# A graph attention layer on one core: both source gathers at the head of TensorE's step, edge products and q at its end, with fewer signals

## The chip, the cores and the metric

One core of a Trainium2 chip runs the whole program. Times are device microseconds. The kernel before was run three times: 1643.61, 1643.82 and 1644.98 us, median 1643.82 us. One more execution was recorded by the hardware profiler; all rows below come from it.

## The reference, cut to what matters

6250 nodes with 64 features, 206250 edges sorted by destination, 4 heads of 16 features:

```python
Qh = (x @ Wq.T + bq).reshape(n, H, D)
Kh = (x @ Wk.T + bk).reshape(n, H, D)
Vh = (x @ Wv.T + bv).reshape(n, H, D)
Ee = (edge_attr @ We.T + be).reshape(-1, H, D)
score = (Kh[src] * Qh[dst] * (1.0 / np.sqrt(D)) * Ee).sum(-1)
score = jnp.exp(jnp.clip(score, -5.0, 5.0))
msg = Vh[src] * score[..., None]
wV = jax.ops.segment_sum(msg, dst, num_segments=n)
x = _layernorm(x + wV.reshape(n, H * D), axis=-1)
```

## The kernel before, in words

A first part projects all nodes to a table of k and v (f32) and a table of q (in three bf16 parts) in device memory. The middle part, nearly the whole time, goes over the edges. A tile is 128 edges; a group is eight tiles; there are 202 groups, the last with four tiles. Work on a group is a *step*; buffers rotate over four slots (slot = group mod 4), and four steps are called a *turn* below. A last part normalises the rows.

k and v of an edge's source come in two ways. For most tiles GpSimd issues an indirect DMA that gathers 128 rows of the table (`gather`, L293). For two tiles of each group in slots 0 to 2 and one in slot 3 (`PE_OF = (2, 2, 2, 1)`, groups 2 to 199) the row of x itself is gathered by TensorE: VectorE makes a one-hot matrix of the sources (`make_src_onehot`, L882), TensorE multiplies it with all of x, split in a high and a low part (`gather_x`, 14 matmuls, L744 and L745), VectorE selects the right one of seven candidates (`select_x`, L894 and L900), TensorE transposes the result (`turn_x`, L754), ScalarE copies it to SBUF (L847), TensorE projects it to k and v (`project`, L762 and L764), and ScalarE copies those into the group's kv buffer (L854). Both the one-hot and the bank of the gathered x have two buffers.

The other work of a group: TensorE makes the edge products (`multiply_edges`, L700 and L704) and fetches q with a one-hot of the destinations (`fetch_q`, L719); VectorE multiplies k with q (L931), then with the edge products (L937), sums over a head (L942), clips (L946); ScalarE takes exp (L844); VectorE multiplies with v (msg, L953); TensorE sums the messages of a group to a window of 64 nodes (`sum_messages`, L733); VectorE adds the sums to the accumulator (L913, L919). ScalarE also makes the two one-hots of the destinations: the transposed one from a square and a Relu (L807, L812), the other from eight squares, one for each tile (`square_distances`, L821), and a Relu (`make_onehot`, L832). SP issues the loads of a group four groups ahead (`load_next`).

The order of each engine is written out by hand in its own `step`, and the engines meet by semaphores alone. In step g TensorE gathers for group g+2, transposes and projects for g+1, sums messages of g-1, and makes edge products and q of g+1. VectorE does the scores of g, selects x of g+1 and g+2, and makes source one-hots of g+2 and g+3. ScalarE makes destination one-hots of g+2, exp of g, and the two copies for g+1. An engine runs its instructions in the order written; a wait holds all that stand behind it.

Of the kernel before, what the change touches and what calls it, by code (L numbers as in the profile page):

```python
# [14 lines left out]
P = 128  # L15
# [9 lines left out]
T = 8  # L25
# [4 lines left out]
SLOTS = 4  # L30
# [29 lines left out]
def gnn_kernel(nc, xT, x_nodes, x_blocks, w_kvq, We_t, be_row, src_tab, src_rows, src_cols, dst_tab,  # L60
               dst_rows, dst_first, attr, out):
    ctx = ExitStack()
    with ctx:
# [176 lines left out]
        ee_made = sem("ee_made")  # L240
# [22 lines left out]
        assert len(pass_sems) == 6 * SLOTS + 27  # L263
# [368 lines left out]
        with nc.Fori(0, passes) as this_pass:  # L632
            with nc.Block() as block:
                @block.sync
                def _(sp):
                    def load_next(g, i, slot):

                        sp.wait_ge(kv_gathered[slot], 16 * gathered(slot, i - 1))
                        sp.sem_inc(loads_begun, 1)
                        sp.dma_start(idx[:, slot, :], src_tab[ds(g, 1), :, :].rearrange("o p t -> (o p) t"))\  # L640
                          .then_inc(idx_loaded[slot], 16)
                        if not (isinstance(g, int) and g < PE_FROM + SLOTS):
                            sp.wait_ge(src_onehot_made, first_q(i - 1, slot) + PE_OF[slot])
                        sp.sem_inc(loads_begun, 1)
                        sp.wait_ge(ee_made, 2 * (g - SLOTS + 1))
                        sp.wait_ge(dst_squared, g - SLOTS + 1)
                        sp.wait_ge(qe_made, 2 * (g - SLOTS + 1))
                        sp.sem_inc(loads_begun, 1)
                        load_edges(sp, g, slot)
                        load_window(sp, g, slot)  # L650
                        load_sources(sp, g, i, slot)
# [39 lines left out]
                def _(pe):  # L691
                    def multiply_edges(g, i, slot):

                        n = pairs_of(g)
                        pe.wait_ge(attr_loaded[slot], 16 * (i + 1))
                        if not (isinstance(g, int) and g < 2):
                            pe.wait_ge(kqe_made, g - 1)
                        halves = [slice(half * W, (half + 1) * W) for half in range(2)]
                        for half in range(2):
                            pe.matmul(edge_ps[slot % 2][:, half, 0, 0:n, :], ones[halves[half], :],  # L700
                                      be_sb[halves[half], 0:n, :], start=True, stop=False)
                        for k in range(n):
                            for half in range(2):
                                mm = pe.matmul(edge_ps[slot % 2][:, half, 0, k, :],  # L704
                                               attr_sb[halves[half], slot, k * P:(k + 1) * P],
                                               we_sb[halves[half], :], start=False, stop=(k == n - 1))
                                if k == n - 1:
                                    mm.then_inc(ee_made, 1)

                    def fetch_q(g, i, slot):  # L710
# [4 lines left out]
                        for k in range(n):  # L715
                            for s in range(3):
                                for half in range(2):
# [4 lines left out]
                                    if k == n - 1 and s == 2:  # L722
                                        mm.then_inc(qe_made, 1)
# [33 lines left out]
                    def project(g, j):  # L757
# [5 lines left out]
                        for n, half in enumerate(halves):  # L763
                            pe.matmul(turn_sum[:, n, 3, :], xg_t_sb[half, :], w_half[half, :], start=False, stop=True)\  # L764
                              .then_inc(kv_projected, 1)

                    def step(g, i, j, odd):
# [3 lines left out]
                        for k in range(ahead)[0:1]:  # L771
                            gather_x(first_q(i, j + 2), parity_of(odd, j + 2, 0))
# [10 lines left out]
                        for k in range(ahead)[1:2]:  # L783
                            gather_x(first_q(i, j + 2) + 1, parity_of(odd, j + 2, 1))
# [15 lines left out]
                def _(act):  # L800
                    def make_onehot_t(g, i, slot):
# [8 lines left out]
                        if not (isinstance(g, int) and g < 2):  # L810
                            act.wait_ge(qe_made, 2 * (g - 1))
# [23 lines left out]
                    def step(g, i, j):  # L835
# [8 lines left out]
                        act.activation(p_ps[j % 2][:, 0:n], score_c[j % 2][:, 0:n], ACT.Exp).then_inc(exp_made, 1)  # L844
                        if turned:
                            act.wait_ge(x_turned, g - (PE_FROM - 2))
                            act.copy(xg_t_sb[:, :], turn_bank[:, 0, :]).then_inc(x_turned_kept, 1)  # L847
                        if ahead:
                            square_distances(g + 2, 0, T // 2)
                        if turned:  # L850
                            act.wait_ge(kv_projected, first_q(i, j + 1) + turned)
# [4 lines left out]
                        if ahead:  # L856
                            square_distances(g + 2, T // 2, T)
                            make_onehot(g + 2, slot2)
# [14 lines left out]
                def _(dve):  # L873
# [48 lines left out]
                    def step(g, i, j, odd):  # L922
# [7 lines left out]
                        dve.wait_ge(qe_made, 2 * (g + 1))  # L930
# [5 lines left out]
                        dve.wait_ge(ee_made, 2 * (g + 1))  # L936
# [11 lines left out]
                        if pe_tiles(g + 1, (j + 1) % SLOTS) == 2:  # L948
                            select_x(g + 1, i, j + 1, 1, odd)
                        if pe_tiles(g + 2, (j + 2) % SLOTS) == 2:  # L950
                            make_src_onehot(g + 2, i, j + 2, 1, odd)
# [6 lines left out]
                        if pe_tiles(g + 2, (j + 2) % SLOTS):  # L958
                            select_x(g + 2, i, j + 2, 0, odd)
                        if pe_tiles(g + 3, (j + 3) % SLOTS):  # L960
                            make_src_onehot(g + 3, i, j + 3, 0, odd)

                    dve.memset(xg_sb[:, :, 1, :], 0.0).then_inc(xg_padded, 1)
                    make_src_onehot(PE_FROM, 0, PE_FROM, 0, 0)
# [187 lines left out]
```

## Time and profile before

| | |
|---|---|
| median of the runs | 1643.82 us |
| the profiled execution | 1646.6 us, span of its instructions 1644.8 us |
| TensorE busy (matmuls) | 1569.9 us, 95% |
| VectorE busy | 1430.6 us, 87% |
| GpSimd busy (gathers and others) | 1219.0 us, 74%; issue of a DMA is not counted |
| ScalarE busy | 931.3 us, 57% |
| mean granted clock of TensorE | 0.976 |

Busy shares are means over the span. In a timeline, a row gives the start, the duration and, in square brackets, how long the engine stood idle before it and what released it. PE is TensorE's matmuls, PEld its weight loads, DVE VectorE, ACT ScalarE, POOL GpSimd.

### The profile page before, as it was taken

The numbers are of one execution on the slowest core, as the hardware profiler recorded it, in microseconds if no ns is written. First come the engines' busy times: TensorE is split into PE (matmuls) and PEld (weight loads), VectorE is DVE, ScalarE is ACT, GpSimd is POOL, SyncE is SP. The second block draws the span as 40 slices with busy tenths as digits, with TensorE's granted clock in tenths as the row PEclk, the third lists the DMA queues.
The fourth block names the chain that finished last, engine by engine and source line by source line (L and its number), as shares of the span: only waits on it lengthen the run. The fifth ranks groups of instructions, "written<-read, shape, count | busy, mean of one in ns | idle before, by whom it ended". The sixth has DMA issues, their size and how long they took to land. (4 is left out here: it accounts for less than half of the span.)

```text
span 1644.8 us, 58065 instructions
## 1 busy us (share of the span) xinstructions
PE 1569.9 (95%) x18046; PEld 1408.8 (86%) x18046; DVE 1430.6 (87%) x2542; ACT 931.3 (57%) x2857; POOL 1219.0 (74%) x1298
## 2 busy tenths in 40 slices
PE   6699999999999999999999999999999999999993
PEld 6598888889888888888888888888888888888883
DVE  6598998998898898889888989889888989988985
ACT  3555655656555655655655555555555565565562
POOL 6677777777777777777777777777777777777774
PEclk8799999999999999999999999999999999999995
DMA  9755555555555555545555555555555555555541
GB/s 300 176 144 142 146 141 140 148 139 138 139 148 140 137 142 145 140 135 150 140 137 144 144 139 138 143 140 142 140 143 142 142 136 140 148 140 136 148 115 61
DMA packets 197529, 236.36 MB, mean 144 GB/s; under 512 B 95864, under 2 KB 122592, under 8 KB 197312
## 3 DMA queue, kind: packets, MB, share of 16 engines
q1 hardware_dynamic: 156992, 152.99, 32.3%
q0 software_dynamic: 40512, 83.05, 21.0%
q8 instruction: 14, 0.23, 0.1%
q14 instruction: 11, 0.09, 0.0%
HBM read 228.46 MB, written 7.40 MB: 143 GB/s over the span
## 5 line engine op out<-in xcount | busy, mean ns | idle before, releaser
L293 POOL DMA_INDIRECT kv<-kv_table,idx x1266 | 1201.2, 949 | 395.0 <-issue 381.3
L744 PE MATMUL xg_bank<-x_hi,src_onehot 128*128 128x448 f32 x2422 | 903.0, 373 | 7.1 <-DVE src_onehot L882 0.7
L745 PE MATMUL xg_bank<-x_lo,src_onehot 128*128 128x448 f32 x2422 | 882.5, 364 | 0.0
L744 PEld LDWEIGHTS xg_bank<-x_hi,src_onehot 128*128 128x128 f32 x2422 | 454.4, 188 | 54.1 <-issue 12.0
L745 PEld LDWEIGHTS xg_bank<-x_lo,src_onehot 128*128 128x128 f32 x2422 | 454.9, 188 | 32.9
L821 ACT ACTIVATE distance<-iota_w,dst_neg 128x64 f32<-128x64 f32 x1612 | 428.8, 340 | 0.0
L882 DVE TENSOR_TENSOR src_onehot<-r_row,xg_bank 128x896 fp32r<-128x896 f32 x346 | 372.9, 1078 | 0.0
L894 DVE SCALAR_TENSOR_TENSOR x_sel<-iota_v,src_block,xg_bank 128x448 f32<-128x448 f32 x346 | 234.6, 678 | 60.1 <-PE xg_bank L745 53.3
L847 ACT COPY xg_t_sb<-turn_sum 128x128 f32<-128x128 f32 x198 | 52.8, 266 | 355.8 <-PE turn_sum L754 344.9
L900 DVE TENSOR_REDUCE xg_sb<-x_sel 128x64 f32<-128x448 f32 x346 | 214.5, 620 | 11.9
L931 DVE TENSOR_TENSOR kq<-kv,edge_ps 128x512 f32<-128x512 f32 x202 | 138.3, 685 | 91.9 <-DMA kv<-kv_table,idx 79.1
L704 PE MATMUL edge_ps<-we_sb,attr_sb 64*128 64x64 f32 x3224 | 216.0, 269 | 0.0
L704 PEld LDWEIGHTS edge_ps<-we_sb,attr_sb 64*128 64x128 f32 x3224 | 204.1, 190 | 1.7
L844 ACT ACTIVATE edge_ps<-edge_ps 128x32 f32<-128x32 f32 x202 | 36.7, 182 | 269.8 <-DVE edge_ps L946 261.3
L733 PEld LDWEIGHTS turn_sum<-onehot,msg 128*64 128x64 f32 x3224 | 112.1, 139 | 59.7 <-issue 52.9
L733 PE MATMUL turn_sum<-onehot,msg 128*64 128x64 f32 x3224 | 140.1, 230 | 14.4 <-DVE acc L919 14.4
L807 ACT ACTIVATE dst_square<-dst_row,minus_row 128x512 f32<-128x512 int32 x202 | 143.6, 711 | 16.4 <-PEq L326 16.4
L812 ACT ACTIVATE onehot_t<-dst_square 128x512 bf16<-128x512 f32 x202 | 127.3, 630 | 23.3 <-PE edge_ps L719 0.3
L953 DVE TENSOR_TENSOR msg<-kv,edge_ps 128x512 f32<-128x512 f32 x202 | 137.1, 679 | 3.6 <-ACT edge_ps L844 3.6
L942 DVE TENSOR_REDUCE edge_ps<-kqe 128x32 f32<-128x512 f32 x202 | 137.6, 681 | 0.1
L937 DVE TENSOR_TENSOR kqe<-kq,edge_ps 128x512 f32<-128x512 f32 x202 | 135.9, 673 | 0.1
L832 ACT ACTIVATE onehot<-distance 128x512 f32<-128x512 f32 x202 | 127.6, 632 | 10.4
(113 smaller groups left out, 963.9 us busy)
## 6 DMA issues: line engine op xcount, KB each, us to landing
attr_sb<-attr SPq DMA_DIRECT2D x201, 256.0 KB
dst_row<-dst_rows SPq DMA_DIRECT2D x402, 128.0 KB
kv<-kv_table,idx POOLq DMA_INDIRECT x1266
r_row<-r_table SPq DMA_DIRECT2D x148, 128.0 KB
q_win<-q_table SPq DMA_DIRECT2D x404, 24.0 KB
idx<-src_tab SPq DMA_DIRECT2D x206, 4.0 KB, 4.0
r_row<-r_table SPq DMA_DIRECT2D x50, 64.0 KB
kv_table<-kv_stage SPq DMA_DIRECT2D x7, 448.0 KB, 6.2
```

What stands on the lines that cost most here:

```text
L293: pool.indirect_dma_start(out=kv[:, slot, t, :], out_offset=None, in_=kv_table, in_offset=bass.IndirectOffsetOnAxis(ap=idx[:, slot, t:t + ...
L704: mm = pe.matmul(edge_ps[slot % 2][:, half, 0, k, :], attr_sb[halves[half], slot, k * P:(k + 1) * P], we_sb[halves[half], :], start=False, ...
L733: mm = pe.matmul(sum_ps[half, slot % 2, 0:W], msg[:, slot % 2, t, :], onehot[:, slot, t, :], start=(t < 2), stop=(t >= n - 2))
L744: pe.matmul(xg, src_onehot[:, parity, u, :], x_hi[:, u, :], start=(u == 0), stop=False)
L745: mm = pe.matmul(xg, src_onehot[:, parity, u, :], x_lo[:, u, :], start=False, stop=(u == U - 1))
L807: act.activation(dst_square[:, 0:n], dst_row[:, slot, 0:n], ACT.Square, bias=minus_row[:, ds(g, 1)]).then_inc(dst_squared, 1)
L821: made = act.activation(distance[:, t, :], iota_w[:, :], ACT.Square, bias=dst_neg[:, ds(g, 1), t:t + 1].rearrange("p o t -> p (o t)"))
L882: dve.tensor_tensor(src_onehot[:, parity, :, :], r_row[:, slot, k:k + 1, :].to_broadcast([P, U, P]), node_of[parity].unsqueeze(2).to_broad ...
L894: dve.scalar_tensor_tensor(out=x_sel[:, :, :].rearrange("p f v -> p (f v)"), in0=iota_v[:, :], scalar=src_block[:, ds(q, 1)], in1=bank(xg_ ...
L900: dve.tensor_reduce(xg_sb[:, j % 2, k, :], x_sel[:, :, :], AX_X, ALU.add).then_inc(x_summed, 1)
L931: dve.tensor_tensor(by_half(kq[:, 0:n, :]), by_half(kv[:, slot, 0:n, 0:F]), edge_pairs(slot, 1, n), ALU.mult).then_inc(kq_made, 1)
L942: dve.tensor_reduce(score[slot % 2][:, 0:n * H], kqe[:, 0:n, :].rearrange("p t (h d) -> p (t h) d", d=D), AX_X, ALU.add).then_inc(score_su ...
```

## The change

TensorE's step: both source gathers of group g+2 come first, then transpose, message sums, projection, edge products and q. Before, the second gather stood at the end of the step.

VectorE's step: it selects the first x of g+2 ahead of the messages, then makes the first source one-hot of g+3, selects the second x of g+2 and makes the second one-hot of g+3. Before, the second x of g+1 and the second one-hot of g+2 came ahead of the messages, and the first ones of g+2 and g+3 behind them.

ScalarE's step: all eight squares follow exp; then the copy of the transposed x, the Relu of the one-hot, the copy of k and v. Before: copy of the transposed x, four squares, copy of k and v, four squares, Relu.

Signals: the semaphore of the edge products is gone; q gives one increment in place of two, at its last matmul, which stands behind the edge products; the projection gives one increment in place of one for each tile.

```diff
@@ -642,9 +641,8 @@
                         if not (isinstance(g, int) and g < PE_FROM + SLOTS):
                             sp.wait_ge(src_onehot_made, first_q(i - 1, slot) + PE_OF[slot])
                         sp.sem_inc(loads_begun, 1)
-                        sp.wait_ge(ee_made, 2 * (g - SLOTS + 1))
                         sp.wait_ge(dst_squared, g - SLOTS + 1)
-                        sp.wait_ge(qe_made, 2 * (g - SLOTS + 1))
+                        sp.wait_ge(qe_made, g - SLOTS + 1)
                         sp.sem_inc(loads_begun, 1)
                         load_edges(sp, g, slot)
                         load_window(sp, g, slot)
@@ -701,11 +699,9 @@
                                       be_sb[halves[half], 0:n, :], start=True, stop=False)
                         for k in range(n):
                             for half in range(2):
-                                mm = pe.matmul(edge_ps[slot % 2][:, half, 0, k, :],
-                                               attr_sb[halves[half], slot, k * P:(k + 1) * P],
-                                               we_sb[halves[half], :], start=False, stop=(k == n - 1))
-                                if k == n - 1:
-                                    mm.then_inc(ee_made, 1)
+                                pe.matmul(edge_ps[slot % 2][:, half, 0, k, :],
+                                          attr_sb[halves[half], slot, k * P:(k + 1) * P],
+                                          we_sb[halves[half], :], start=False, stop=(k == n - 1))
                     def fetch_q(g, i, slot):
@@ -719,8 +715,7 @@
                                     mm = pe.matmul(edge_ps[slot % 2][:, half, 1, k, :],
                                                    onehot_t[rows, slot % 2, k * P:(k + 1) * P], q_win[rows, slot, s, :],
                                                    start=(s == 0), stop=(s == 2))
-                                    if k == n - 1 and s == 2:
-                                        mm.then_inc(qe_made, 1)
+                        mm.then_inc(qe_made, 1)
                     def sum_messages(g, slot):
@@ -761,15 +756,15 @@
                         for n, half in enumerate(halves):
                             pe.matmul(turn_sum[:, n, 3, :], ones[half, :], b_kv[half, :], start=True, stop=False)
                         for n, half in enumerate(halves):
-                            pe.matmul(turn_sum[:, n, 3, :], xg_t_sb[half, :], w_half[half, :], start=False, stop=True)\
-                              .then_inc(kv_projected, 1)
+                            mm = pe.matmul(turn_sum[:, n, 3, :], xg_t_sb[half, :], w_half[half, :], start=False, stop=True)
+                        mm.then_inc(kv_projected, 1)
                     def step(g, i, j, odd):
                         last = isinstance(g, int) and g + 1 == G
                         ahead = pe_tiles(g + 2, (j + 2) % SLOTS)
-                        for k in range(ahead)[0:1]:
-                            gather_x(first_q(i, j + 2), parity_of(odd, j + 2, 0))
+                        for k in range(ahead):
+                            gather_x(first_q(i, j + 2) + k, parity_of(odd, j + 2, k))
                         turned = pe_tiles(g + 1, (j + 1) % SLOTS)
                         if turned:
                             turn_x(g + 1, i, j + 1)
@@ -780,8 +775,6 @@
                         if not last:
                             multiply_edges(g + 1, i + (j + 1) // SLOTS, (j + 1) % SLOTS)
                             fetch_q(g + 1, i + (j + 1) // SLOTS, (j + 1) % SLOTS)
-                        for k in range(ahead)[1:2]:
-                            gather_x(first_q(i, j + 2) + 1, parity_of(odd, j + 2, 1))
                     pe.wait_ge(xg_padded, 1)
                     multiply_edges(0, 0, 0)
@@ -808,7 +801,7 @@
                                        bias=minus_row[:, ds(g, 1)]).then_inc(dst_squared, 1)
                         act.wait_ge(dst_squared, g + 1)
                         if not (isinstance(g, int) and g < 2):
-                            act.wait_ge(qe_made, 2 * (g - 1))
+                            act.wait_ge(qe_made, g - 1)
                         act.activation(onehot_t[:, slot % 2, 0:n], dst_square[:, 0:n], ACT.Relu, bias=1.0, scale=-1.0)\
                            .then_inc(onehot_t_made, 1)
@@ -842,20 +835,19 @@
                             make_onehot_t(g + 2, i2, slot2)
                         act.wait_ge(score_clipped, g + 1)
                         act.activation(p_ps[j % 2][:, 0:n], score_c[j % 2][:, 0:n], ACT.Exp).then_inc(exp_made, 1)
+                        if ahead:
+                            square_distances(g + 2, 0, T)
                         if turned:
                             act.wait_ge(x_turned, g - (PE_FROM - 2))
                             act.copy(xg_t_sb[:, :], turn_bank[:, 0, :]).then_inc(x_turned_kept, 1)
                         if ahead:
-                            square_distances(g + 2, 0, T // 2)
+                            make_onehot(g + 2, slot2)
                         if turned:
-                            act.wait_ge(kv_projected, first_q(i, j + 1) + turned)
+                            act.wait_ge(kv_projected, g - (PE_FROM - 2))
                             if not (isinstance(g, int) and g + 1 < SLOTS):
                                 act.wait_ge(msg_made, g - SLOTS + 2)
                             act.copy(kv[:, (j + 1) % SLOTS, T - turned:T, :], turn_sum[:, 0:turned, 3, :])\
                                .then_inc(pe_kv_made, 1)
-                        if ahead:
-                            square_distances(g + 2, T // 2, T)
-                            make_onehot(g + 2, slot2)
                     for g in range(2):
                         make_onehot_t(g, 0, g)
@@ -927,13 +919,12 @@
                         dve.wait_ge(kv_gathered[slot], 16 * gathered(slot, i))
                         if pe_tiles(g, slot):
                             dve.wait_ge(pe_kv_made, g - (PE_FROM - 1))
-                        dve.wait_ge(qe_made, 2 * (g + 1))
+                        dve.wait_ge(qe_made, g + 1)
                         dve.tensor_tensor(by_half(kq[:, 0:n, :]), by_half(kv[:, slot, 0:n, 0:F]), edge_pairs(slot, 1, n),
                                           ALU.mult).then_inc(kq_made, 1)
                         if not (isinstance(g, int) and g < 2):
                             add_sums(g - 2, (slot - 2) % SLOTS, nodes)
                         dve.wait_ge(kq_made, g + 1)
-                        dve.wait_ge(ee_made, 2 * (g + 1))
                         dve.tensor_tensor(by_half(kqe[:, 0:n, :]), by_half(kq[:, 0:n, :]), edge_pairs(slot, 0, n),
                                           ALU.mult).then_inc(kqe_made, 1)
                         if not (isinstance(g, int) and g < 2):
@@ -945,23 +936,26 @@
                         dve.wait_ge(score_summed, g + 1)
                         dve.tensor_scalar(score_c[slot % 2][:, 0:n * H], score[slot % 2][:, 0:n * H], -CLIP, CLIP,
                                           ALU.max, ALU.min).then_inc(score_clipped, 1)
-                        if pe_tiles(g + 1, (j + 1) % SLOTS) == 2:
-                            select_x(g + 1, i, j + 1, 1, odd)
-                        if pe_tiles(g + 2, (j + 2) % SLOTS) == 2:
-                            make_src_onehot(g + 2, i, j + 2, 1, odd)
+                        ahead = pe_tiles(g + 2, (j + 2) % SLOTS)
+                        farther = pe_tiles(g + 3, (j + 3) % SLOTS)
+                        if ahead:
+                            select_x(g + 2, i, j + 2, 0, odd)
                         dve.wait_ge(exp_made, g + 1)
                         dve.tensor_tensor(msg[:, slot % 2, 0:n, :].rearrange("p t (h d) -> p t h d", d=D),
                                           kv[:, slot, 0:n, F:2 * F].rearrange("p t (h d) -> p t h d", d=D),
                                           p_ps[slot % 2][:, 0:n * H].rearrange("p (t h) -> p t h", h=H)
                                           .unsqueeze(3).to_broadcast([P, n, H, D]),
                                           ALU.mult).then_inc(msg_made, 1)
-                        if pe_tiles(g + 2, (j + 2) % SLOTS):
-                            select_x(g + 2, i, j + 2, 0, odd)
-                        if pe_tiles(g + 3, (j + 3) % SLOTS):
+                        if farther:
                             make_src_onehot(g + 3, i, j + 3, 0, odd)
+                        if ahead == 2:
+                            select_x(g + 2, i, j + 2, 1, odd)
+                        if farther == 2:
+                            make_src_onehot(g + 3, i, j + 3, 1, odd)
                     dve.memset(xg_sb[:, :, 1, :], 0.0).then_inc(xg_padded, 1)
-                    make_src_onehot(PE_FROM, 0, PE_FROM, 0, 0)
+                    for k in range(PE_OF[PE_FROM % SLOTS]):
+                        make_src_onehot(PE_FROM, 0, PE_FROM, k, 0)
                     for g in range(SLOTS):
                         step(g, 0, g, 0)
                     with dve.Fori(0, (ITERS - 2) // 2) as two:
```

## Rows read from the trace of the kernel before

**Rows 1.** Long groups, 200 to 1600 us: count, busy, mean ns, idle before

```profile
L293 POOL DMA_INDIRECT kv<-kv_table,idx x1120 | 1059.6, 946 | 341.6 <-issue 330.9 <-DVE msg L953 10.7
```

**Rows 2.** Waits: engine line, releaser, us in total, times, longest

```profile
DVE kq L931 <- DMA kv<-kv_table,idx: 79.1, 72, 6.7
...
PEld turn_sum L754 <- DVE xg_sb L900: 26.8, 39, 1.1
```

**Rows 3.** Timeline of PE in the first turns, 50 to 120 us

```profile
71.27 0.33 PE L754 MATMUL turn_sum<-ident,xg_sb 128*128 128x128 f32 x1 [0.42 <-DVE xg_sb L900]
...
73.44 0.51 PE L719 MATMUL edge_ps<-q_win,onehot_t 64*128 64x64 bf16 x24
...
77.04 0.27 PE L754 MATMUL turn_sum<-ident,xg_sb 128*128 128x128 f32 x1
...
102.02 0.27 PE L754 MATMUL turn_sum<-ident,xg_sb 128*128 128x128 f32 x1
```

**Rows 4.** Timeline of all engines, 800 to 812 us: one step on PE

```profile
807.37 0.51 PE L719 MATMUL edge_ps<-q_win,onehot_t 64*128 64x64 bf16 x24
...
807.81 0.47 PE L744 MATMUL xg_bank<-x_hi,src_onehot 128*128 128x448 f32 x1
...
811.76 0.36 PE L745 MATMUL xg_bank<-x_lo,src_onehot 128*128 128x448 f32 x1
```

**Rows 5.** Timeline, 813.5 to 819 us, with a single-gather step

```profile
813.58 0.27 PE L754 MATMUL turn_sum<-ident,xg_sb 128*128 128x128 f32 x1
...
813.88 0.68 DVE L894 SCALAR_TENSOR_TENSOR x_sel<-iota_v,src_block,xg_bank 128x448 f32<-128x448 f32 x1 [0.65 <-PE xg_bank L745]
...
814.40 0.23 PE L762 MATMUL turn_sum<-b_kv,ones 64*128 64x128 bf16 x2
...
815.13 1.08 DVE L882 TENSOR_TENSOR src_onehot<-r_row,xg_bank 128x896 fp32r<-128x896 f32 x1
...
815.69 0.51 PE L719 MATMUL edge_ps<-q_win,onehot_t 64*128 64x64 bf16 x24
...
816.41 0.69 DVE L931 TENSOR_TENSOR kq<-kv,edge_ps 128x512 f32<-128x512 f32 x1 [0.20 <-PE edge_ps L719]
...
818.95 0.18 ACT L844 ACTIVATE edge_ps<-edge_ps 128x32 f32<-128x32 f32 x1 [0.59 <-DVE edge_ps L946]
```

**Rows 6.** Timeline of ACT, 50 to 120 us: exp, eight squares

```profile
64.55 0.18 ACT L844 ACTIVATE edge_ps<-edge_ps 128x32 f32<-128x32 f32 x1
64.63 2.01 ACT L821 ACTIVATE distance<-iota_w,dst_neg 128x64 f32<-128x64 f32 x8
```

**Rows 7.** Timeline, 1597.5 to 1622 us: the last steps

```profile
1597.53 0.51 PE L719 MATMUL edge_ps<-q_win,onehot_t 64*128 64x64 bf16 x24
...
1600.14 0.97 PE L733 MATMUL turn_sum<-onehot,msg 128*64 128x64 f32 x16 [1.84 <-DVE acc L919]
...
1600.96 0.27 ACT L847 COPY xg_t_sb<-turn_sum 128x128 f32<-128x128 f32 x1
...
1601.29 0.28 PE L762 MATMUL turn_sum<-b_kv,ones 64*128 64x128 bf16 x1 [0.17 <-ACT xg_t_sb L847]
...
1603.53 1.03 PE L719 MATMUL edge_ps<-q_win,onehot_t 64*128 64x64 bf16 x23
...
1605.41 0.69 DVE L931 TENSOR_TENSOR kq<-kv,edge_ps 128x512 f32<-128x512 f32 x1 [3.64 <-DMA kv<-kv_table,idx]
...
1610.07 0.85 PE L719 MATMUL edge_ps<-q_win,onehot_t 64*128 64x64 bf16 x24
...
1615.55 0.69 DVE L931 TENSOR_TENSOR kq<-kv,edge_ps 128x512 f32<-128x512 f32 x1 [6.70 <-DMA kv<-kv_table,idx]
...
1619.35 0.53 PE L719 MATMUL edge_ps<-q_win,onehot_t 64*128 64x64 bf16 x12
1621.07 0.42 DVE L931 TENSOR_TENSOR kq<-kv,edge_ps 128x256 f32<-128x256 f32 x1 [1.81 <-DMA kv<-kv_table,idx]
```

**Rows 8.** Stretches: us, busy by engine, PEclk, DMA share, GB/s

```profile
1601.00:1602.00 1.00, 0.82 (x10) 0.72 (x8) 0.69 (x1) 1.00 (x6) 0.70 (x2) 0.50 0.11 33
```

## What it does to the time: the prediction, made before the run

> **What bounds the kernel now.** I read the busy shares of the page, then the long groups and the waits, then the timelines of TensorE, VectorE and ScalarE over one turn of four steps. The busy shares point at TensorE (95%), but they mix two stages. The reader is to see first that in the steady stretch GpSimd's 1120 gathers cost (1059.6 + 341.6) / 1120 = 1.251 us each, and that the idle part of it is issue [rows 1]: GpSimd never stands still. A turn has 4 x 8 - 7 = 25 gathers, so it costs 31.28 us. Second, VectorE's kq waited 72 times for a gathered kv to land [rows 2]: the other engines wait for GpSimd.
>
> TensorE is hardly faster. In the first turns, where gathers made ahead still last, it sets the pace: 71.27 to 102.02 is 30.75 us for a turn, and its three steps with two source gathers take (102.02 - 77.04) / 3 = 8.33 us each [rows 3]. So TensorE has some 0.5 us a turn to spare against GpSimd, and whether a wait on TensorE costs anything is decided by these 0.5 us. From the q matmuls of tile group 2 (73.44 [rows 3]) to those of group 198 (1597.53 [rows 7]) there are 49 turns: 31.10 us each, between both paces.
>
> **The change part by part.**
>
> *Signals.* Edge products lose their two, q and the projection one each. q comes after the edge products on the same engine and kq waits for q already, so nothing waits longer for the joined signal, and the removed waits of VectorE and SP end before the ones that stay. I cost it at nothing; q's matmuls last 0.51 and kq starts 0.72 after their begin [rows 5], so at most 0.21 of waking up could be saved, which the low end below holds.
>
> The Trainium skill, "TensorE: Matmul & The Clock Gate", section "The cost: per-tile semaphore tail", says that increments of matmuls go out one after another, about 26 ns each. By that rule q is announced 26 ns earlier, an estimate of 1.3 us less over 49 turns. No row here separates it.
>
> *Order on TensorE and VectorE.* The matmuls stay the same. Between two transposes there was the second source gather of one group and the first of the next; now there are both of one group. A selected x is ready a step earlier, and TensorE's wait for it (39 times, 26.8 us [rows 2]) goes. While GpSimd sets the pace this returns nothing: what is late next is the gathered kv. VectorE has the same instructions. In a two-source step its second selection begins 0.30 behind the end of the gather, and selection and one-hot take 815.13 + 1.08 - 813.88 = 2.33 [rows 5]; that ends 0.16 us before the next kq can start (working in rival 3). I cost it at nothing. One step of four has a single gather, and it moves: it was the one before the transpose of slot 3, now it is the one before that of slot 2. On SP no DMA moves against another; r_row is asked for where it was.
>
> *Order on ScalarE.* Here is the price. Before, the copy of the transposed x came right behind exp, with four squares on either side of the copy of kv. Now all eight squares of group g+2 stand between exp and the copy. Behind it on ScalarE wait the one-hot of g+2 and the copy of kv; on TensorE, in order, the projection, edge products and q of g+1, for which VectorE's next kq waits.
>
> In the step with one source gather this is late. All counted from the start of q's matmuls:
> - TensorE unhindered: 0.44 to the first gather matmul; 14 of them at (811.76 - 807.81) / 19 = 0.208 are 2.91 [rows 4]; 0.82 from transpose to projection (813.58, 814.40 [rows 5]). Sum 4.17.
> - The chain over the other engines: 0.72 to kq (815.69, 816.41), 2.54 to exp (818.95) [rows 5], 0.08 to the first square, 2.01 for eight of them less 0.10 by which an instruction of ScalarE starts before its forerunner ends (64.55 + 0.18 against 64.63 [rows 6]), and 0.33 from the copy to the projection (1600.96, 1601.29 [rows 7]). Sum 5.58.
>
> TensorE waits 5.58 - 4.17 = 1.41 us in front of the projection. In a two-source step the transpose is 2.91 later, 7.08 stands against 5.58, and there is no wait.
>
> The first term is the uncertain one. Its ends are 0.51, the duration of q's matmuls, and 0.93, as much above 0.72 as 0.51 is below. I take 0.72: VectorE idles there in the new order, as in that row.
>
> *The sum.* One-source step: 5.58 + 1.29 from projection to the next q (814.40, 815.69) = 6.87. A turn: 6.87 + 3 x 8.33 = 31.86. This is over GpSimd's 31.28, so TensorE, VectorE and ScalarE as a ring set the pace from the first turn to the last, and GpSimd gets 0.6 us a turn of waiting for msg.
>
> Head: I leave q of group 2 at 73.44; the same gathers and edge products stand before it, in another order. Its bounds are a whole wait more or less, 1.4 us. Then 73.44 + 49 x 31.86 = 1634.6 against 1597.53: 37.1 us late.
>
> Tail: the last steps waited 3.64, 6.70 and 1.81 us for gathers [rows 7], and this cover gives a part back. From q of 198: 5.58 to the projection, 3.27 to the end of the next q (1601.29 to 1603.53 + 1.03), 0.21 to kq of 199. From there 1610.07 + 0.85 - 1605.41 + 0.21 = 5.72 to kq of 200, and 1619.35 + 0.53 - 1615.55 + 0.21 = 4.54 to kq of 201. Together 19.32, where it was 1621.07 - 1597.53 = 23.54. So 4.2 come back: 37.1 - 4.2 = 32.9 us.
>
> The profiled execution took 1646.6 us around a span of 1644.8; the runs shown have a median of 1643.82, 0.2% less. 1646.6 + 32.9 = 1679.5, by the ratio to the median 1676.7: I say 1677. With 0.51 in the chain the turn is 31.65 and the excess 22.6, with 0.93 32.07 and 43.2. The likeliest case's own range is 1666 to 1687.
>
> **The rivals.**
> 1. *Not slower: the squares fit into the spare time.* Place: ScalarE in the one-source step. With the chain at 5.00 a turn is at GpSimd's 31.28, the lateness (31.28 - 31.10) x 49 = 8.8, and 8.8 - 4.2 = 4.6 is left (1648). With 4.91 or less nothing is left: 1644. That is 0.67 below my 5.58. For it: GpSimd's pace hides everything else in this trace, and the wait for the selected x goes. Against it: 4.9 of the 5.58 are durations or steps of rows that have nothing to do with who sets the pace. Clearly faster is hardly to be had, as GpSimd needs its 25 x 1.251 a turn.
> 2. *The clock falls.* After 1.84 us without a matmul [rows 7] the granted clock was 0.50 in 1601 to 1602 [rows 8], 1.2 instead of 2.4 GHz. The waits for selected x, 26.8 / 39 = 0.7 us each, left it alone. My 1.41 lies between. Price: projection to the end of q is 3.27 at the low level against 814.40 to 815.69 + 0.51 = 1.80 at the high one, so 1.5 us, and 0.9 as a guess for gather matmuls until it returns. In every turn that is 49 x 2.4 = 118: 1795 us; in one turn of five 24: 1701 us. Against it: dense gathers stand on both sides of the wait, and there were none behind it at 1600.
> 3. *VectorE becomes the ring.* From a step's q start its second gather ends at 0.44 + 2 x 2.91 = 6.26, the selection starts at 6.56, the one-hot ends at 8.89, and the next kq could start at 8.33 + 0.72 = 9.05. Only 0.16 is spare. An overrun of 0.1 to 0.3 in two steps of a turn adds 10 to 29: 1687 to 1706. Against it: over a whole turn VectorE is busy 87% of 31.1, 27 us of 31.86.
>
> **How the numbers follow.** Forecast 70%, rival 1 11%, rival 2 12%, rival 3 7%. The time is that of the forecast, 1677. The low end, 1650, is a chain shorter by 0.5 us, just short of rival 1; the high end, 1702, holds most of rival 3 and rival 2 in a fifth of the turns. Rival 1 and the dearer half of rival 2 stay outside, some 2 in 10. A measurement of this kernel tells 0.2% (3.3 us) from no change. Of rival 1's 11%, 3 are faster, 7 within 0.2% and 1 slower: faster 0.03, same 0.07, slower 0.90.
>
> **What would show it.** Right: in the waits of the changed kernel TensorE's projection waits about 50 times some 1.4 us for ScalarE's copy; a turn takes 31.7 to 32.0 us from the first to the last; kq no longer waits for kv in the steady stretch; GpSimd waits some 0.6 us a turn for msg; the clock stays at 0.97 or more. Wrong: kq still waits for kv and a turn stays at 31.3 (rival 1); the granted clock falls in the steady slices (rival 2); TensorE waits for the source one-hot or a two-source step takes over 8.4 (rival 3).

## The result, and the profile after

The changed kernel takes 1681.94 us (median of 8 runs, 1679.98 to 1683.48) against 1643.79 for the kernel before: 1.0229 times the time, 95% interval 1.0218 to 1.0240, or 38 us more. Predicted were 1677, with 1666 to 1687 as the forecast's own range. Its profiled execution took 1682.12 us around a span of 1680.3; the span grew by 35.5 us, where the sum of the prediction had 32.9. The medians differ by more than the spans because the profiled execution of the kernel before lies 2.8 us above its median (1646.6 against 1643.82) and that of the changed kernel 0.2.

The waits of the changed kernel, whole span (engine line, releaser, us in total, times, longest). L757 is the projection's first matmul, L842 the copy of the transposed x, L292 GpSimd's gather, L923 kq:

```profile
...
DVE x_sel L886 <- PE xg_bank L740: 118.5, 197, 1.9
PEld turn_sum L757 <- ACT xg_t_sb L842: 65.7, 49, 2.5
DVE kq L923 <- PE edge_ps L715: 62.2, 64, 4.8
PEld turn_sum L728 <- issue: 59.3, 201, 2.1
PE turn_sum L757 <- ACT xg_t_sb L842: 59.1, 49, 2.3
...
POOL kv L292 <- DVE msg L944: 25.6, 65, 0.9
```

Both waits of [rows 2] are gone: kq no longer waits for a gathered kv, and TensorE no longer for a selected x. The new one is the projection's, 49 times 1.2 us, behind ScalarE's copy. GpSimd, whose gaps in the stretch of [rows 1] were all about 0.30 us long, whatever ended them, now stands still at times:

```profile
L292 POOL DMA_INDIRECT kv<-kv_table,idx x1100 | 1040.6, 946 | 359.7 <-issue 335.3 <-DVE msg L944 24.4
```

(Long groups, 200 to 1600 us, as in [rows 1].) 1100 gathers in 1400 us are 1.273 us for one, where 1120 were 1.251; a gather itself still takes 946 ns. Of the gaps between two gathers 21 are longer than 0.35 us, where there was none before. Together they are 24 us above 0.30 each, or 0.55 us a turn. Ten of them end with msg and eleven with nothing that the profile shows ("issue"); one of each kind comes in every four turns:

```profile
808.32 0.94 POOL L292 DMA_INDIRECT kv<-kv_table,idx  x1 [0.92 <-DVE msg L944]
...
826.25 0.94 POOL L292 DMA_INDIRECT kv<-kv_table,idx  x1 [1.95 <-issue]
```

One turn on TensorE in the changed kernel, transposes alone; in this turn the loop does not jump back:

```profile
799.82 0.27 PE L749 MATMUL turn_sum<-ident,xg_sb 128*128 128x128 f32 x1
...
805.31 0.27 PE L749 MATMUL turn_sum<-ident,xg_sb 128*128 128x128 f32 x1
...
814.86 0.27 PE L749 MATMUL turn_sum<-ident,xg_sb 128*128 128x128 f32 x1
...
823.18 0.27 PE L749 MATMUL turn_sum<-ident,xg_sb 128*128 128x128 f32 x1
...
831.51 0.27 PE L749 MATMUL turn_sum<-ident,xg_sb 128*128 128x128 f32 x1
```

It takes 31.69 us, against 30.75 in [rows 3] and GpSimd's 31.28. Three of the four intervals are bare work (5.49, 8.32, 8.33); the one from 805.31 to 814.86 is 9.55. What stands in it is the answer to [rows 5], the step with one source gather, all engines:

```profile
801.92 0.51 PE L715 MATMUL edge_ps<-q_win,onehot_t 64*128 64x64 bf16 x24
...
802.48 0.69 DVE L923 TENSOR_TENSOR kq<-kv,edge_ps 128x512 f32<-128x512 f32 x1 [1.03 <-PE edge_ps L715]
...
805.01 0.18 ACT L837 ACTIVATE edge_ps<-edge_ps 128x32 f32<-128x32 f32 x1 [1.84 <-DVE edge_ps L937]
...
805.13 2.02 ACT L814 ACTIVATE distance<-iota_w,dst_neg 128x64 f32<-128x64 f32 x8
...
805.31 0.27 PE L749 MATMUL turn_sum<-ident,xg_sb 128*128 128x128 f32 x1
...
807.05 0.24 ACT L842 COPY xg_t_sb<-turn_sum 128x128 f32<-128x128 f32 x1
...
807.35 0.23 PE L757 MATMUL turn_sum<-b_kv,ones 64*128 64x128 bf16 x2 [1.15 <-ACT xg_t_sb L842]
```

From q to the projection it is 5.43 us (predicted 5.58): 0.56 to kq, 2.53 to exp, 0.12 to the squares, 1.92 to the copy, 0.30 to the projection. The transpose that the copy reads was begun at 805.31 and took 0.27; it had been done for almost 1.5 us when the copy began.

Where the 35.5 us come from: q of group 2 starts at 74.32 (73.44 before; 0.7 of this is a later start of the whole middle part), q of group 198 at 1637.66 (1597.53), and from there to the last kq it is 18.95 us in place of 23.54. So the last steps begin 40.1 us late and give 4.6 of it back. The 49 turns take 31.91 on average. From transpose to transpose they are 31.70 and 31.98 in alternation, the first one 34.08 and the last 33.13.

### The profile page after: what moved, and what is told of

Same layout as the page of the kernel before. It is cut to its first block and busy times, and to the rows that moved or that the text cites. A ratio compares the mean times of both kernels' runs of the same rounds, so it can differ in the third digit from the quotient of the medians.

```text
span 1680.3 us, 57401 instructions
## 1 busy us (share of the span) xinstructions
PE 1563.3 (93%) x18046; PEld 1409.7 (84%) x18046; DVE 1432.7 (85%) x2542; ACT 933.9 (56%) x2857; POOL 1220.7 (73%) x1298
## 5 line engine op out<-in xcount | busy, mean ns | idle before, releaser
L292 POOL DMA_INDIRECT kv<-kv_table,idx x1266 | 1202.5, 950 | 418.1 <-issue 391.5
L814 ACT ACTIVATE distance<-iota_w,dst_neg 128x64 f32<-128x64 f32 x1612 | 407.5, 335 | 0.0
L923 DVE TENSOR_TENSOR kq<-kv,edge_ps 128x512 f32<-128x512 f32 x202 | 138.4, 685 | 68.0 <-PE edge_ps L715 62.2
L842 ACT COPY xg_t_sb<-turn_sum 128x128 f32<-128x128 f32 x198 | 51.5, 260 | 186.1 <-PE turn_sum L749 186.1
```

The lines of the kernel that those rows point to most:

```text
L292: pool.indirect_dma_start(out=kv[:, slot, t, :], out_offset=None, in_=kv_table, in_offset=bass.IndirectOffsetOnAxis(ap=idx[:, slot, t:t + ...
L814: made = act.activation(distance[:, t, :], iota_w[:, :], ACT.Square, bias=dst_neg[:, ds(g, 1), t:t + 1].rearrange("p o t -> p (o t)"))
L923: dve.tensor_tensor(by_half(kq[:, 0:n, :]), by_half(kv[:, slot, 0:n, 0:F]), edge_pairs(slot, 1, n), ALU.mult).then_inc(kq_made, 1)
```

## The experiments

"S" is the theory of the prediction: the squares between exp and the copy close a ring over TensorE, VectorE and ScalarE that is slower than GpSimd. Its rival "O" blames the new order of gathers and selections on TensorE and VectorE. Each comparison is with the kernel before, run beside it (1643.8 to 1645.0 us).

**a_old_scalar: the changed kernel with ScalarE's old order.**

```diff
-  exp, squares 0..7, copy of x, Relu, copy of kv
+  exp, copy of x, squares 0..3, copy of kv, squares 4..7, Relu
```

> The changed kernel with ScalarE's old order (copy of the transposed x right behind exp, squares in two halves). Theory S (the squares ahead of the copy hold TensorE's projection): the wait of 1.15 us per turn goes, TensorE's turn falls from 31.7 to 31.9 us to about 30.5, below GpSimd's 31.28, and the time is 1644 us (1642 to 1647). Rival O (the order of gathers and selections on TensorE and VectorE makes it slow): it stays at 1675 to 1685 us.

Measured 1654.93 us, 1.0063 (1.0048 to 1.0078). Neither theory gave this number: 27 of the 38 us go, so the squares carry most of the loss, but 11 stay. The projection waits no more; right behind it another wait has come up. Timeline of TensorE in this kernel, the step with one gather and what follows it:

```profile
823.97 0.27 PE L749 MATMUL turn_sum<-ident,xg_sb 128*128 128x128 f32 x1
...
826.08 0.51 PE L715 MATMUL edge_ps<-q_win,onehot_t 64*128 64x64 bf16 x24
827.33 0.47 PE L739 MATMUL xg_bank<-x_hi,src_onehot 128*128 128x448 f32 x1 [0.74 <-DVE src_onehot L875]
```

and of VectorE, the one-hot that it waits for:

```profile
826.12 2.08 DVE L875 TENSOR_TENSOR src_onehot<-r_row,xg_bank 128x896 fp32r<-128x896 f32 x2
```

The first source one-hot of slot 0 is begun at 826.12, behind msg, when q is already being fetched. A turn is 31.27 us, as long as GpSimd's by chance (h_onehot_early below), and 31.56 where the loop jumps back.

**b_new_scalar: the kernel before with ScalarE's new order alone.**

```diff
-  exp, copy of x, squares 0..3, copy of kv, squares 4..7, Relu
+  exp, squares 0..7, copy of x, Relu, copy of kv
```

> The kernel before with ScalarE's new order alone. Theory S: the one-source step waits too. There the first gather matmul comes 0.65 us behind the start of q, so TensorE unhindered is at 0.65 + 2.91 + 0.82 = 4.38 against a chain of 5.43: about 1.05 us of wait, a turn of 30.67 + 1.05 = 31.7 us, and 1668 to 1682 us. Rival O: 1644 us, as before.

Measured 1677.70 us, 1.0200 (1.0184 to 1.0216): inside the range of S, and O is out as the main cause. The projection waits 50 times, 53.9 us in all, and a turn is 31.72 to 31.90, but for two: the first (33.58) and one of 33.45, in which the granted clock fell after a wait no longer than a dozen others that left it alone. TensorE's row of that wait, and stretches behind it (us, busy, granted clock, DMA share, GB/s):

```profile
526.00 0.23 PE L762 MATMUL turn_sum<-b_kv,ones 64*128 64x128 bf16 x1 [1.14 <-ACT xg_t_sb L849]
```

```profile
527.00:528.00 1.00, 1.00 (x33) 1.00 0.69 161
528.00:529.00 1.00, 1.00 (x4) 0.58 0.22 58
529.00:530.00 1.00, 1.00 (x4) 0.50 0.54 186
```

Alone, ScalarE's order costs 34 us and the order of the two other engines 11. Together they cost 38 and not 45, because the longer wait covers the other one: in the changed kernel the next gather follows q by 0.44 us, in a_old_scalar by 1.25.

**c_signals: the kernel before with the new signals alone.**

```diff
-  mm.then_inc(ee_made, 1); mm.then_inc(qe_made, 1) per half
+  mm.then_inc(qe_made, 1) once
...
-  .then_inc(kv_projected, 1) per tile
+  mm.then_inc(kv_projected, 1) once
```

> The kernel before with the signals of the changed one alone. Theory S: 1644 us, within 2 us, since GpSimd sets the pace. Rival G (the joined signals delay kq or the copy of kv by waiting for the last of their matmuls): over 1648 us.

Measured 1644.45 us, 1.0001 (0.9992 to 1.0010). The signals cost and give nothing while GpSimd sets the pace.

**d_6_ahead: six squares ahead of the copy, two behind it.**

```diff
-  squares 0..7, copy of x
+  squares 0..5, copy of x, squares 6..7
```

> The changed kernel with six of the eight squares ahead of the copy of the transposed x and two behind it. Theory S: the chain is two pitches of 0.24 us shorter, 4.95 in place of 5.43 us, the wait about 0.7 us, a turn 31.2 to 31.5 us, next to GpSimd's 31.28: 1644 to 1654 us. Rival O: 1675 to 1685 us. Rival T (any wait of TensorE in that step costs its whole length): a third less than the loss of the changed kernel, 1670 us.

Measured 1658.99 us, 1.0092 (1.0078 to 1.0106): 5 us above the range of S in time. The projection waits 37.1 us in all (0.73 each), as S says, and a turn is 31.27 and 31.56, which S had at 31.2 to 31.5. So the range of the time was too low for its own turn: it compared that turn with GpSimd's 31.28 and not with the 31.10 that the kernel before has on average. The turns are also the same as in a_old_scalar. By the chain two squares shorter alone they would be 31.22 and 31.50; the other 0.05 us are in the next gather, which follows q by 0.50 us and not by 0.44. So d_6_ahead agrees with S and can hardly tell a second ring from it; h_onehot_early and g_edges_first do.

**h_onehot_early: a_old_scalar with the first source one-hot ahead of msg.**

```diff
   select_x(g + 2, i, j + 2, 0, odd)
+  make_src_onehot(g + 3, i, j + 3, 0, odd)
   msg
-  make_src_onehot(g + 3, i, j + 3, 0, odd)
```

> ScalarE's old order in the changed kernel, as in a_old_scalar (which took 1654.9 us with a turn of 31.27 and 31.56 us), and in VectorE's step the first source one-hot of g+3 ahead of msg. Theory S2 (behind the ring over ScalarE lies a second one: in the one-source step TensorE's next gather waits 0.8 us for a one-hot made behind msg): the wait shrinks to about 0.1 us, a turn of TensorE to 30.5 to 30.8 us, GpSimd sets the pace again: 1642 to 1647 us. Rival B2 (the loop's back edge alone costs the 11 us of a_old_scalar): 1653 to 1656 us.

Measured 1643.81 us, 0.9998 (0.9989 to 1.0007). With the one-hot moved, the turn is 30.67 and 30.96 in the first half of the run, kq waits for the gathered kv again (82 times), and GpSimd's row is that of [rows 1]:

```profile
L292 POOL DMA_INDIRECT kv<-kv_table,idx x1122 | 1058.9, 944 | 342.0 <-issue 329.5 <-DVE msg L947 12.5
```

Two moved groups of instructions, eight squares and one one-hot, are enough to explain the loss: with both elsewhere, whatever else the new order costs (30.96 in place of 30.67 in every second turn) lies under GpSimd's pace.

**g_edges_first: the changed kernel with the edge products ahead of the projection on TensorE.**

```diff
-  project(g + 1); multiply_edges(g + 1); fetch_q(g + 1)
+  multiply_edges(g + 1); project(g + 1); fetch_q(g + 1)
```

> The changed kernel with the edge products ahead of the projection on TensorE. Theory S2: the edge products (about 1 us) run in the wait for ScalarE's copy, so the ring over ScalarE falls to some 30.9 us a turn; the second ring over VectorE's one-hot (31.27, and 0.3 more in every second turn) takes over: 1653 to 1658 us. Rival S (the ring over ScalarE is the only one): 1644 to 1649 us.

Measured 1656.73 us, 1.0074 (1.0058 to 1.0089). ScalarE's order is the new one here, the wait is filled with other work, and the time, inside the range of S2, goes no further down than to the second ring: turns of 31.27 and 31.56 once more.

**i_boundary: the changed kernel, its loop cut behind the gathers.** In the changed kernel TensorE stands still for 0.22 us in front of a gather in every second turn, always at the place where its loop jumps back. The list of waits puts 10 of these 23 gaps down to "issue" and 13, of the same length, to the source one-hot. Where the loop ends there is a gap of 1.26 within a gather. TensorE's timeline of the changed kernel at both places:

```profile
856.99 0.51 PE L715 MATMUL edge_ps<-q_win,onehot_t 64*128 64x64 bf16 x24
857.72 0.47 PE L739 MATMUL xg_bank<-x_hi,src_onehot 128*128 128x448 f32 x1 [0.22 <-issue]
```

```profile
1624.91 0.37 PE L740 MATMUL xg_bank<-x_lo,src_onehot 128*128 128x448 f32 x1 [1.26 <-issue]
```

```diff
   def step(g, ...):
-      gather_x of g + 2
       turn_x, sum_messages, project, multiply_edges, fetch_q
+      gather_x of g + 3
```

> The changed kernel with the same order of instructions on TensorE, but the step is cut behind the gathers, so that the loop jumps back behind gather matmuls and not behind q's. Theory B (in the changed kernel the jump back shows: 0.30 us in every second turn between q and the next gather, and 1.4 us where the loop ends): 24 x 0.3 + 1.4, about 8 us less, 1672 to 1676 us. Rival (the 0.30 is a wait for a one-hot or for VectorE): 1681 to 1683 us.

Measured 1677.14 us, 1.0195 (1.0181 to 1.0209), 1 us above the range of B. The alternation is gone, and so are all 24 gaps, those put down to the one-hot too: a turn is 31.69 to 31.85, and the last one too, but for three turns of this run that took 33.4 to 33.9. The two runs with the highest mean granted clock, 0.977 and 0.976, took 1674.19 and 1675.03 us, inside the range of B; the three at 0.974 took 1677 to 1679. Stretches of TensorE around one of them (us, busy, granted clock, DMA share, GB/s), after a wait of 1.31 us in front of the projection at 233.91:

```profile
232.00:233.00 1.00, 0.60 (x16) 1.00 0.66 178
233.00:234.00 1.00, 0.09 (x4) 1.00 0.45 125
234.00:235.00 1.00, 1.00 (x22) 1.00 0.52 109
235.00:236.00 1.00, 1.00 (x33) 0.87 0.75 153
236.00:237.00 1.00, 1.00 (x4) 0.50 0.40 54
237.00:238.00 1.00, 1.00 (x5) 0.50 0.64 238
238.00:239.00 1.00, 1.00 (x4) 0.50 0.72 225
239.00:240.00 1.00, 1.00 (x6) 0.92 0.68 213
```

The clock went to 1.2 GHz for some three and a half microseconds. The price is 33.4 - 31.7 = 1.7 us, which rival 2 had at 2.4. In the changed kernel the steady waits of 1.15 to 1.25 us left the clock alone; after its first wait, 1.92 us at 73.02, it fell, which is in the turn of 34.08. The length of the wait alone does not tell: the clock fell after the 1.14 us shown above in b_new_scalar, stayed up after another wait of 1.31 us in this run, and stayed up after the first wait of d_6_ahead, 1.40 us.

**f_12_ahead: four more squares, into a spare buffer, ahead of the copy.**

```diff
   for t in range(first, min(end, n)):
       square into distance[:, t, :]
+      if t < 4: the same square into spare[:, t, :]
```

> The changed kernel with four more squares, into a spare buffer, between exp and the copy: the wait in front of the projection grows from 1.2 to about 2.1 us. Theory S: 0.95 us more a turn, 1682 + 49 x 0.95 = 1728 us, with the granted clock as before. Rival C (a wait of that length lets the clock fall in every turn, as it did once at the first wait of 1.9 us of the changed kernel, at about 2.3 us): 1728 + 113 = 1841 us and a granted clock well under 0.97; between the two, if it falls in some turns.

Measured 1814.65 us, 1.1037 (1.1020 to 1.1053), between S and C and nearer to C. A turn is 34.53 us on average, 2.69 above the 31.84 of two steady turns of the changed kernel: 0.95 for the squares and 1.74 for the clock. The clock fell after 42 of the 49 waits of 2.0 to 2.25 us, for 3.4 us after 30 of them and for 6.8 us after 12. It stayed up after seven, among them the first, and turns without a fall took 32.6 to 33.1. One of the falls:

```profile
831.00:832.00 1.00, 0.01 (x2) 1.00 0.39 101
832.00:833.00 1.00, 1.00 (x20) 1.00 0.51 123
833.00:834.00 1.00, 1.00 (x34) 0.83 0.28 70
834.00:835.00 1.00, 1.00 (x3) 0.50 0.11 25
...
836.00:837.00 1.00, 1.00 (x4) 0.50 0.83 264
837.00:838.00 1.00, 1.00 (x7) 0.96 0.62 194
```

**n_24_gathers: the kernel before without one of GpSimd's 25 gathers of a turn.**

```diff
-  return 2 * pairs_of(g) - pe_tiles(g, slot)
+  dropped = slot == 3 and not (isinstance(g, int) and not 4 <= g < PE_END)
+  return 2 * pairs_of(g) - pe_tiles(g, slot) - (1 if dropped else 0)
```

> The kernel before without one of GpSimd's 25 gathers of each turn (the seventh of slot 3, from group 7 on; those 128 edges then use old values of k and v). Theory P (GpSimd's gathers set the pace of the kernel before): GpSimd needs 24 x 1.251 = 30.0 us a turn, TensorE's 30.67 takes over from the first turn to the last, 49 x (31.10 - 30.67) = 21 us less, and up to 6 more where the last steps no longer wait for gathers: 1616 to 1624 us, kq without waits for kv in the steady stretch. Rival (TensorE or VectorE sets it, the waits for kv are covered): 1640 to 1645 us.

Measured 1619.30 us, 0.9851 (0.9835 to 0.9867), inside the range of P. Every turn from the second to the last is 30.66 to 30.68, no kq waits for a gathered kv, and now GpSimd is the one that waits:

```profile
POOL kv L294 <- DVE msg L954: 41.1, 49, 1.1
```

So the kernel before is bound by GpSimd's gathers, and TensorE's ring lies 0.6 us a turn under it. It is bound so once the gathers made ahead are used up: its turns 2 to 12 take 30.67, as here, and the later ones mostly 31.0 to 31.6.

**k_early_21 and m_after_early: four more gathers made ahead of the middle part,** in the kernel before and in the changed one.

```diff
-EARLY = (T, T, 1)
+EARLY = (T, T, 5)
```

> The kernel before with four more gathers of GpSimd made ahead of the middle part (21 in place of 17), in a stretch where GpSimd stood still for 8.3 us. Theory P (GpSimd's gathers set the pace of the kernel before): 4 x 1.251 = 5.0 us less, 1639 us (1638 to 1641). Rival (TensorE or VectorE sets it): 1644 us.

> The changed kernel with the same four gathers more ahead. Theory S (the ring over TensorE, VectorE and ScalarE sets the pace of the changed kernel, GpSimd waits for msg): no gain, 1680 to 1684 us. Rival P2 (GpSimd still sets it, only slowed down): 1677 us.

The first measured 1644.93 us, 1.0014 (1.0001 to 1.0027), the second 1684.64, 1.0260 (1.0240 to 1.0281). m brings no gain, as S says, but its median lies 0.6 us above the range of S. Both medians stand over runs in two heaps: four of k's twelve runs took about 1652 us, the others 1643.6 to 1645.1, and two of m's five about 1692, the others 1682.1 to 1684.6. The heaps appear only in the kernels with the four gathers ahead; why is open.

k does not bear out P, but it didn't make the cut that was meant. The gathers ahead end at 54.65 in place of 48.47, and the middle part begins later on every engine, GpSimd's first gather at 61.34 in place of 56.77, so 4.6 of the 5.0 us were spent ahead of it (1.4 us in m, against the changed kernel). What holds the middle part up is open. It is not the long one among the gathers ahead, 4.15 us in place of 0.95, which every trace has: 3.0 to 4.2 us with 17 gathers ahead too. Timeline of GpSimd in k_early_21:

```profile
40.52 4.15 POOL L293 DMA_INDIRECT kv<-kv_table,idx  x1 [0.30 <-issue]
44.98 0.94 POOL L293 DMA_INDIRECT kv<-kv_table,idx  x1 [0.30 <-issue]
...
61.34 0.94 POOL L293 DMA_INDIRECT kv<-kv_table,idx  x1 [6.69 <-issue]
```

It was n_24_gathers that settled P.

**l_both_early: the candidate.** a_old_scalar with both moves (one-hot ahead of msg, loop cut behind the gathers) and the four gathers ahead.

> The candidate: the changed kernel with ScalarE's old order, the first source one-hot ahead of msg, the jump back behind the gathers, and the four gathers more ahead. By theories S, S2, B and P a turn of TensorE is 30.5 to 30.7 us, GpSimd's 31.28 is the bound from an earlier start: 1638 to 1641 us. If another ring is left at about 31.3: 1644 us and more.

Measured 1648.89 us, 1.0021 (1.0006 to 1.0036), above the expected 1638 to 1641, with runs mostly in two heaps, near 1642 and near 1652. TensorE's turn is 30.67 without alternation for the first 25 turns, as expected, but the gathers ahead bring nothing here that the median shows. No version that does all the work beat the kernel before; h_onehot_early equals it.

## Why the prediction was right, point by point

*What bounds the kernel before.* Right, and shown: one gather less in a turn takes 24 us off (n_24_gathers). The waits of 10.7 us for msg in [rows 1] do not speak against it, since each is as long as an issue gap, 0.30 us.

*Signals cost nothing.* Right (c_signals). kq does start 0.56 behind q in place of 0.72, but the signal has little part in it. The row I used was not the shortest: in the kernel before, with the old signals, kq starts 0.58 behind q in 29 steps, and with the new signals alone (c_signals) 0.56 in 32. So the joined signal is worth 0.02 us.

*ScalarE's order closes a ring.* Right in place and mechanism: b_new_scalar adds it alone, a_old_scalar takes it out alone. Its size was off: the wait is 1.15 us in most turns and up to 1.25, where the sum had 1.41. Of the 0.26 less, 0.15 are in the chain (5.43 for 5.58), nearly all in the first term, which I had called the uncertain one: q to kq took 0.56, not 0.72. The other 0.11 are on TensorE, which would have been ready 4.28 behind q and not 4.17; this part doesn't change the turn, which goes by the chain.

*Order on TensorE and VectorE at nothing.* This step failed in part. I checked the two-source step for VectorE and not the one-source step, where the first one-hot of the next group is begun behind selection and msg, 5.5 us behind q, while TensorE unhindered would want it 0.7 earlier. It is a second ring of 31.27 us a turn. In the changed kernel the projection's wait hides it (the 13 waits that the list puts down to a one-hot are the loop's jump, i_boundary), so the sum didn't need it; by itself it costs up to 11 us, together with the next point. For the gap that the prediction gave GpSimd, 0.6 us a turn, the run has 0.55, but only a quarter of that ends with msg.

*What the sum lacked.* The jump back of TensorE's loop, 0.28 us in every second turn, and 1.4 at its end: the new cut puts it behind q's short matmuls. That makes 8 us, and i_boundary takes 5 of them back by the medians and 7 to 8 in its two runs with the higher clock; the clock takes the rest there. And there is one fall of the clock at the first wait: counted from q to q the first turn is 33.35 in place of 31.70, so 1.7 us. These 10 us made up for the chain that I had 0.15 too long, some 8 us over 49 turns: a turn of 31.86 in the sum, 31.91 in the run. The mechanism is borne out, but that the turn agrees to 0.05 us is luck, because two errors cancel.

*Tail.* Predicted were 4.2 us, measured 4.6.

*Rivals.* 1: the wait did not fit in; it would have had to fall below 0.7, and even with none the second ring was there. 2: in the changed kernel the clock stayed up in all turns but the first. With waits of the same size it fell in one more turn of b_new_scalar and two more of i_boundary, with 2.0 to 2.25 us in 42 of 49, so the chance of 12% was not too high; the price was 1.7 and not 2.4. The 0.7 us each of [rows 2] that the prediction set beside its 1.41 were gaps of the weight loads; the matmuls stood still 32 times for 12.2 us in all, 0.4 each. 3: VectorE's two-source step held at 8.32 to 8.33; the place was the other step.

## What to carry to other kernels

Where one engine is saturated, find how much time a turn the next ring has to spare before moving anything: here it was 0.6 us, and of two moves the squares took 1.0 and the one-hot, with the jump back, 0.75. When independent work is put ahead of a short instruction that another engine waits for, add up the chain in the shortest step of the loop, not in the typical one, and do so for every engine's list. Filling a wait with work that is ready (edge products ahead of the projection) gives back nearly what reordering the other engine gives back (1656.73 against 1654.93 us), down to the next ring.

## What the runs showed of the hardware that I had not expected

- A jump back in TensorE's loop cost a gap of 0.22 us behind 24 short q matmuls, a turn longer by 0.28, and nothing visible behind gather matmuls of 0.20 us pitch; the loop's end cost a gap of 1.26 us in the same way. The list of waits puts 13 of the 23 gaps down to the source one-hot, though all go with the jump (i_boundary).
- After a wait of TensorE the granted clock fell to 0.50 behind 1.14 and 1.21 us (b_new_scalar, once each), behind two of the waits of 1.31 us (i_boundary), and behind 42 of 49 waits of 2.0 to 2.25 us (f_12_ahead). It stayed up behind the steady waits of 1.15 to 1.25 us of the changed kernel, one of 1.31 us (i_boundary) and the 1.40 us of d_6_ahead's first. So in these traces the length of the wait alone does not decide. It came back after 3.4 us, at times 6.8, at a price of 1.5 to 1.7 us for the shorter fall.
- Of the gathers ahead of the middle part one took 3.0 to 4.2 us on GpSimd in every trace, in place of 0.95. With four more of them the middle part began 1.4 to 4.6 us later; why is open.
